# Attention in one adaLN block: groups two to six with keys per head and two heads in TensorE's row halves

## The chip, the cores and the metric

The kernel runs on all 8 NeuronCores of one Trainium2 chip. Each core computes 256 of the 2048 tokens; nothing is exchanged between cores. The metric is the device time of the slowest core in microseconds.

## The reference

The block (one batch, 2048 tokens, 128 channels) is a layer norm with shift and scale, attention with 16 heads of 64 dimensions, a gated residual, a second layer norm and a mixture of 8 experts of which each token takes 2:

```python
h = _layernorm(x, axis=-1) * (1 + ca) + sa
# attention
qkv = (X @ W_qkv).reshape(b, s, h, d, 3)          # h = 16 heads, d = 64
scores = jnp.einsum('bqhd,bkhd->bhqk', q, k) / scale
weights = jax.nn.softmax(scores, axis=-1)
attn = jnp.einsum('bhqk,bkhd->bqhd', weights, v)
x = x + ga * (attn.reshape(b, s, h * d) @ W_out)
h = _layernorm(x, axis=-1) * (1 + cb) + sb
x = x + gb * _L0_ffn_ref(h, L0_ffn_Wg, L0_ffn_W1, L0_ffn_W2, L0_ffn_W3)
```

## The kernel before

A core holds all 2048 normalised tokens, turned, as zt (channels on the partitions) and, unturned, as zv. It never forms keys or values: for each head the query is multiplied beforehand by the key weights, so that a score is a product of a "query in token space" (128 rows) with the normalised tokens. The first row of it is the constant channel; it carries the negative maximum of the query's scores, so that the exponential needs no bias.

Two heads make a group: 512 query columns (2 heads x 256 own tokens), 8 groups. A group has 8 steps (64 in all, s = 8g + t), each with 2 key tiles of 128 tokens. Operands are split in a high part (fp32r) and a low part, and a product is the sum of three: low x high, high x low, high x high. In a step of groups 1 to 6 stand, on TensorE:

- scores: 2 tiles x 3 products of 512 columns (lines 1404, 1407, 1408), into one pair of the four score banks;
- values of step s - 2 (LAG is 2): 4 high products (lines 1438, 1439) and 2 low ones (line 1448), accumulated over a group in one of two banks ACC, used in turn by groups;
- maxima for the group after: products of 128 queries with 512 keys (line 1277), each into one of two auxiliary banks AUX in turn. A group has 16 such units (4 query blocks x 4 key chunks), UNITS_BY_STEP says how many a step does. After the last unit the maxima are turned by TensorE (turn_maxima), negated by VectorE and sent by SP into row 0 of q_high;
- now and then a fill of the ACC bank that the group doesn't use (LATER by step, OUT_AT for the output): the next queries (q), key weights (bk), query-key weights (m), value weights (bv), value-output weights (vo), and twice a group the output of the group before (out, line 1350). later_fill lets each wait until the fill before it in the same bank was taken (wait_taken).

ScalarE does per step one exponential over two banks (line 767) and one cast to p_high (line 772), and then takes fills (take_later) and, at t = 2, the finished sums (line 744). VectorE does the reductions of the maxima (line 926), the low part of the probabilities p_low of step s - 1 (line 370; GpSimd for steps 1 to 5), the low parts of the queries (line 994), and the output: a reciprocal (line 956) and two additions (line 965). All queues are in order as written; DVE and ACT are these two engines in the rows.

Group 0 and group 7 do their steps in halves (products of 256 columns). While group 3's work runs, SP asks for the expert weights w1, w2, w3 once the last queries are filled; GpSimd scales and splits them (lines 545, 554, 558), and the first expert product (hidden_units, line 1516) waits for all splits. In the first microseconds TensorE runs idle products (line 1146, full, and line 1152, in two row halves of 64).

## Time and profile before

| | before |
|---|---|
| median of 3 runs | 277.85 us (277.80 to 277.92) |
| profiled execution | 277.72 us |
| span of its slowest core | 276.1 us (cores 274.9 to 276.1) |
| granted TensorE clock, mean | 1.000 on all cores |
| TensorE busy | 269.9 us, 98% |
| VectorE busy | 204.8 us, 74% |
| ScalarE busy | 175.7 us, 64% |
| GpSimd busy | 96.9 us, 35% |

The span is from the first to the last instruction of the core; some 1.6 us of the execution lie around it. A product's row lasts longer than the time it takes from the next one, since products are pipelined: the distance of the starts is what counts. An fp32 product stands in the trace as two records, an fp32r product as one.

### The profile page before, as it was taken

What the parts mean: (1) busy time and instruction counts of PE and PEld (TensorE: products, weight loads), DVE (VectorE), ACT (ScalarE), POOL (GpSimd) and SP (SyncE); (2) the same over time, 40 slices, a digit from 0 to 9 for tenths busy, and PEclk for the clock granted to TensorE, in tenths of its full rate; (3) what the DMA queues carried; (4) which work ended last, traced back from release to release, by engine and by line L of the source; (5) the groups of instructions that cost most, each with busy time, mean ns of one, the idle gap of its engine ahead of it and who ended that gap; (6) DMA issues with size and microseconds to landing.
All of it is one profiled execution on the core that took longest, in us unless ns stands there. A gap on an engine that the chain in (4) does not pass through costs nothing.

```text
span 276.1 us, 5289 instructions; the slowest of 8 cores (274.9 to 276.1 us)
## 1 busy us (share of the span) xinstructions
PE 269.9 (98%) x1503; PEld 233.0 (84%) x1503; DVE 204.8 (74%) x352; ACT 175.7 (64%) x221; POOL 96.9 (35%) x151
## 2 busy tenths in 40 slices
PE   7989999999999999999999999999999999999996
PEld 7768999998878888888888888888888889998886
DVE  4966967586868688868888899899978645475781
ACT  2595956467656766567656765666666777665761
POOL 6757395960020000000000699999600000024510
PEclk9999999999999999999999999999999999999999
DMA  6930000000000000000029100000000000000000
GB/s 148 291 80 0 2 0 2 1 0 2 0 0 4 0 0 4 0 0 2 0 108 311 42 0 0 2 0 1 4 0 0 1 2 0 2 0 4 0 1 21
DMA packets 3875, 7.17 MB, mean 26 GB/s; under 512 B 620, under 2 KB 2440, under 8 KB 3464
## 3 DMA queue, kind: packets, MB, share of 16 engines
q1 hardware_dynamic: 3560, 6.70, 8.6%
q8 instruction: 14, 0.23, 0.4%
q10 hardware_dynamic: 288, 0.13, 0.2%
q14 instruction: 13, 0.11, 0.1%
HBM read 6.69 MB, written 0.13 MB: 25 GB/s over the span
## 4 chain that ended last, share of the span: by engine, by line
PE 96%; ACT 1%; issue 1%; POOL 1%; ACTq 0%; POOLq 0%
PE psum L1407 11%; PE psum L1448 11%; PE psum L1404 11%; PE psum L1408 11%; PE psum L1438 11%; PE psum L1439 11%; PE psum L1277 10%; PE psum L1350 3%; PE psum L1146 3%; PE psum L1516 1%; PE psum L1519 1%; PE psum L1517 1%; PE psum L1535 1%; PE psum L1338 1%; PE psum L1173 1%; PE psum L1167 1%
## 5 line engine op out<-in xcount | busy, mean ns | idle before, releaser
L926 DVE TENSOR_REDUCE max_parts<-psum 128x1 f32<-128x512 f32 x128 | 87.0, 689 | 33.5 <-PE psum L1277 31.0
L767 ACT ACTIVATE probs<-psum 128x1024 f32<-128x1024 f32 x63 | 64.7, 1027 | 61.8 <-PE psum L1408 59.1
L370 DVE TENSOR_TENSOR p_low<-probs,p_high 128x1024 fp32r<-128x1024 f32 x58 | 74.7, 1287 | 10.3 <-ACT p_high L772 9.2
L772 ACT CAST p_high<-probs 128x1024 fp32r<-128x1024 f32 x63 | 66.2, 1051 | 8.8
L1404 PE MATMUL psum<-q_low,zt_high 128*128 128x512 f32 (+1 forms) x160 | 58.1, 363 | 0.0
L1407 PE MATMUL psum<-q_high,zt_high 128*128 128x512 f32 (+1 forms) x160 | 55.7, 348 | 0.0
L1408 PE MATMUL psum<-q_high,zt_low 128*128 128x512 f32 (+1 forms) x160 | 55.6, 348 | 0.0
L1438 PE MATMUL psum<-p_high,zv_high 128*128 128x512 f32 (+1 forms) x160 | 53.5, 347 | 0.0
L1439 PE MATMUL psum<-p_high,zv_low 128*128 128x512 f32 (+1 forms) x160 | 53.4, 347 | 0.0
L1277 PE MATMUL psum<-zt_high,q_high 128*128 128x512 f32 x128 | 51.3, 403 | 0.1
L1448 PE MATMUL psum<-p_low,zv_high 128*128 128x512 f32 (+1 forms) x160 | 40.5, 351 | 0.0
L1439 PEld LDWEIGHTS psum<-p_high,zv_low 128*128 128x128 f32 x160 | 30.2, 189 | 4.1
L1407 PEld LDWEIGHTS psum<-q_high,zt_high 128*128 128x128 f32 x160 | 30.2, 189 | 3.9 <-issue 0.2
L1408 PEld LDWEIGHTS psum<-q_high,zt_low 128*128 128x128 f32 x160 | 30.2, 189 | 3.9
L1438 PEld LDWEIGHTS psum<-p_high,zv_high 128*128 128x128 f32 x160 | 30.2, 189 | 3.9
L1404 PEld LDWEIGHTS psum<-q_low,zt_high 128*128 128x128 f32 x160 | 30.3, 189 | 3.3
L545 POOL TENSOR_TENSOR w<-w,gate_rows 128x256 f32<-128x256 f32 x8 | 7.7, 990 | 70.9 <-DMA w<-w_dram 70.9
L1448 PEld LDWEIGHTS psum<-p_low,zv_high 128*128 128x128 f32 x160 | 26.9, 189 | 4.3
L1277 PEld LDWEIGHTS psum<-zt_high,q_high 128*128 128x128 f32 x128 | 24.0, 188 | 4.8 <-issue 0.8
L558 POOL TENSOR_TENSOR w_low<-w,w_high 128x256 fp32r<-128x256 f32 x24 | 20.6, 862 | 0.0
L606 POOL TENSOR_TENSOR rstd<-newton,minus_half 128x1 f32<-128x1 f32 x2 | 2.1, 1060 | 48.8 <-DVE newton L1016 48.8
L554 POOL CAST w_high<-w 128x256 fp32r<-128x256 f32 x24 | 17.4, 729 | 0.1
(163 smaller groups left out, 311.7 us busy)
## 6 DMA issues: line engine op xcount, KB each, us to landing
w<-w_dram SPq DMA_DIRECT2D x3, 1024.0 KB, 10.3
x<-x_dram SPq DMA_DIRECT2D x4, 256.0 KB, 4.9
wv<-wv_dram SPq DMA_DIRECT2D x1, 512.0 KB, 9.0
wout_pairs<-wout_dram SPq DMA_DIRECT2D x2, 256.0 KB, 9.5
wmod<-wmod_dram SPq DMA_DIRECT2D x1, 256.0 KB, 6.6
wk<-wk_dram SPq DMA_DIRECT2D x1, 256.0 KB, 6.8
wq_t<-wq_t_dram SPq DMA_DIRECT2D x1, 256.0 KB, 7.5
wk<-wk_dram SPq DMA_DIRECT2D x1, 192.0 KB, 6.3
```

Of the source, the lines that this page charges most:

```text
L370: engine.tensor_tensor(p_low[:, s % SLOTS, :], probs[:, s % 2, :], p_high[:, s % SLOTS, :].bitcast(F32), ALU.subtract).then_inc(low_ok[by], 1)
L558: pool.tensor_tensor(low, w, high.bitcast(F32), ALU.subtract).then_inc(w_split, 1)
L767: act.activation(probs[:, s % 2, :], psum[:, SCORE + 2 * (s % 2):SCORE + 2 * (s % 2) + 2, :] .rearrange("p a n -> p (a n)"), ACT.Exp, scal ...
L772: act.copy(p_high[:, s % SLOTS, :], probs[:, s % 2, :]).then_inc(high_ok, 1)
L926: dve.tensor_reduce(max_parts[:, g % 2, n:n + 1], aux_bank(work), AX_X, ALU.max).then_inc(aux_taken, 1)
L1277: pe.matmul(aux_bank(work), q_high[:, col:col + P], zt_high[:, BANK * c:BANK * (c + 1)], start=True, stop=True).then_inc(aux_filled, 1)
L1404: pe.matmul(bank, zt_high[:, keys], step_queries(q_low, s), start=True, stop=False)
L1407: pe.matmul(bank, zt_high[:, keys], step_queries(q_high, s), start=False, stop=False)
L1408: ins = pe.matmul(bank, zt_low[:, keys], step_queries(q_high, s), start=False, stop=True)
L1438: pe.matmul(sums(s), zv_high[:, tile, :], high, start=(first_of_sums(s) and i == 0), stop=False)
L1439: pe.matmul(sums(s), zv_low[:, tile, :], high, start=False, stop=False)
L1448: ins = pe.matmul(sums(s), zv_high[:, tile, :], low, start=False, stop=(last_of_sums(s) and i == len(parts(s)) - 1))
```

## The change

For groups 2 to 6 (HEAD_GROUPS) keys are formed. A fill ("k", g, c) makes the keys of both heads of group g for 512 tokens: three products of 512 columns from kb (key weights with the modulation) and zt. ScalarE writes k_high, VectorE k_low. There are four such chunks a group, LATER puts one in the last place of every second step from step 3 to 41. Queries of these groups are plain head queries: three products of 256 columns a group, for two groups in one fill ("qq"), for group 6 beside the last key weights ("kb", 1). The weights q-times-k of these groups go, and so do their splits on GpSimd, which splits the query weights instead and zeroes the rows that carry the maxima.

Head 0 lies in rows 0 to 63, head 1 in rows 64 to 127. Scores are made by products of 64 rows and 256 columns in pairs, one in each row half of TensorE, each into its own bank: low x high, high x low, high x high, and a fourth that adds the negative maximum from a row of ones. Maxima are pairs of 64 rows and 512 columns into both AUX banks, and VectorE reduces both banks by one instruction. Steps of these groups run in twos (two_steps): pair of maxima, scores of both steps, pair of maxima, then values and fills; VectorE, ScalarE and the fills follow this order. In steps 5 to 15 (groups 0 and 1) the maxima for group 2 and 3 are already pairs, between the old full score products. Groups 0, 1 and 7 keep the old form. Row transfers of the maxima are two a group. The expert weights are asked for after step 45. The rest of the diff is buffers.

```diff
-UNITS_BY_STEP = [4, 2, 5, 3, 5, 5] + [3] * 2 + [2] * (STEPS - 8)
-OUT_AT, LAST_OUT_AT = (3, 6), (3, 5)
+UNITS_BY_STEP = [4, 2, 5, 3, 5, 7] + [2] * (STEPS - 6)
+OUT_AT, LAST_OUT_AT = (4, 6), (3, 5)
+HEAD_GROUPS = range(2, GROUPS - 1)
-LATER = {2: "q2", 3: "bk1", 4: "m2", 5: "bv0", 6: "bv1", 9: "vo0", 12: "q3", 13: "m3", 15: "q4", 16: "vo1", 17: "vo2",
-         20: "q5", 21: "q6", 23: "vo3", 24: "q7"}
+LATER = {1: ("kb", 0), 2: ("qq", 2), 4: ("bv", 0), 6: ("qq", 4), 8: ("vo", 0), 16: ("bv", 1), 24: ("vo", 1), 32: ("kb", 1),
+         40: ("vo", 2), 43: ("q", GROUPS - 1), 45: ("vo", 3)}
+LATER.update({STEPS_G * g - 13 + 2 * c: ("k", g, c) for g in HEAD_GROUPS for c in range(KEY_CHUNKS)})
...
@@ sync
-                if g == 4:
-
-                    sp.wait_ge(later_filled, later.index(("q", GROUPS - 1)) + 1)
+                if g == HEAD_GROUPS[-1]:
+
+                    sp.wait_ge(later_filled, later.index(("vo", GROUPS // 2 - 1)) + 1)
                     sp.dma_start(w1[:, :], W1).then_inc(ffn_in, 16)
...
@@ scalar
+            for s in range(STEPS - 1):
+                g, t = divmod(s, STEPS_G)
+                if by_heads(s):
+                    if t == LAG:
+                        take_sums(STEPS_G * g - 1)
+                    probabilities(s)
+                    if s % 2:
+                        take_fills(s - 1)
+                        take_fills(s)
+                    continue
...
@@ vector
+            def two_maxima(u):
+
+                g, b, c = unit_at(u)
+                work = ("pair", u)
+                dve.wait_ge(aux_filled, aux_no[work] + 1)
+                parts_of_heads = max_parts[:, g % 2, :].rearrange("p (h n) -> p h n", h=2)
+                dve.tensor_reduce(parts_of_heads[:, :, KEY_CHUNKS * b + c], psum[:, AUX:AUX + 2, :], AX_X, ALU.max).then_inc(aux_taken, 1)
+                block_maxima(g, u + 1, work)
...
+            def two_steps(s):
+
+                first, second, rest = two_steps_aux(s)
+                for work in first:
+                    take_aux(work)
+                low_part(dve, "dve", s - 1)
+                if by_heads(s - 1):
+                    for w in step_fills(s - 1):
+                        take_later(w)
+                for work in second:
+                    take_aux(work)
+                low_part(dve, "dve", s)
+                for work in rest[0:2]:
+                    take_aux(work)
+                for w in step_fills(s):
+                    take_later(w)
+                for work in rest[2:]:
+                    take_aux(work)
...
@@ tensor
+            def head_keys(bank, g, c):
+
+                at, keys = slice(P * (g - HEAD_GROUPS[0]), P * (g - HEAD_GROUPS[0] + 1)), slice(BANK * c, BANK * (c + 1))
+                return three_products(bank, [a[:, at] for a in (kb_high, kb_low)], (zt_high[:, keys], zt_low[:, keys]))
...
+                for h, rows in enumerate(HEAD_ROWS):
+                    ins = pe.matmul(psum[:, AUX + h, :], q_high[rows, col:col + P], k_high[rows, g % 2, BANK * c:BANK * (c + 1)],
+                                    start=True, stop=True)
+                ins.then_inc(aux_filled, 1)
...
+            def head_scores(s):
+
+                g, t = divmod(s, STEPS_G)
+                if t == 0:
+                    pe.wait_ge(later_dve, later_dve_takes.index(queries_of(g)) + 1)
+                if t % 2 == 0:
+                    pe.wait_ge(later_dve, later_dve_takes.index(("k", g, t // 2)) + 1)
+                pe.wait_ge(expd, s - 1)
+                at = BANK * g
+                for i in range(2):
+                    keys = slice(P * (2 * t + i), P * (2 * t + i + 1))
+                    for n, (w, q) in enumerate(((k_low[:, g % 2, keys], q_high[:, at:at + OWN]), (k_high[:, g % 2, keys], q_low[:, low_cols(g)]),
+                                                (k_high[:, g % 2, keys], q_high[:, at:at + OWN]), (ones_r, q_high[:, at + OWN:at + BANK]))):
+                        if i == t == 0 and n == 3:
+                            pe.wait_ge(row_in, rows_landed(g))
+                        for h, rows in enumerate(HEAD_ROWS):
+                            ins = pe.matmul(psum[:, SCORE + 2 * (s % 2) + h, OWN * i:OWN * (i + 1)], w[rows, :], q[rows, :],
+                                            start=(n == 0), stop=(n == 3))
+                ins.then_inc(scored, 1)
...
+            def two_steps(s):
+
+                first, second, rest = two_steps_aux(s)
+                for work in first:
+                    aux_fill(work)
+                head_scores(s)
+                head_scores(s + 1)
+                for work in second:
+                    aux_fill(work)
+                for n in range(2):
+                    values_high(s + n - LAG)
+                    for work in rest[2 * n:2 * n + 1]:
+                        aux_fill(work)
+                    values_low(s + n - LAG)
+                    for work in rest[2 * n + 1:2 * n + 2]:
+                        aux_fill(work)
+                    for work in step_fills(s + n):
+                        later_fill(work)
```

## Rows read from the trace of the kernel before

**Rows 1.** The page, part 1: busy time and share of the span.
```profile
PE 269.9 (98%) x1503; PEld 233.0 (84%) x1503; DVE 204.8 (74%) x352; ACT 175.7 (64%) x221; POOL 96.9 (35%) x151
```

**Rows 2.** Busy time by stretch, from steps 16, 32, 48 to 56.
```profile
core 4: us, PE busy (x) PEld busy (x) DVE busy (x) ACT busy (x) POOL busy (x), PEclk, DMA share, GB/s
89.50:147.74 58.24, 58.24 (x275) 48.51 (x274) 45.97 (x69) 37.74 (x41) 0.00 (x0) 1.00 0.09 28
147.74:200.47 52.73, 52.73 (x243) 43.62 (x242) 46.87 (x64) 34.25 (x34) 43.69 (x56) 1.00 0.10 31
200.47:225.46 24.99, 24.99 (x122) 20.91 (x121) 18.03 (x26) 17.11 (x17) 0.00 (x0) 1.00 0.00 1
```

**Rows 3.** Timeline, ScalarE (start, us, operation): exponential of step 56.
```profile
225.46 1.03 ACT L767 ACTIVATE probs<-psum 128x1024 f32<-128x1024 f32 x1 [0.58 <-PE psum L1408]
```

**Rows 4.** Timeline, all engines, in a step of group 3.
```profile
133.58 0.39 PE L1408 MATMUL psum<-q_high,zt_low 128*128 128x512 f32 x1
...
134.12 1.03 ACT L767 ACTIVATE probs<-psum 128x1024 f32<-128x1024 f32 x1 [1.44 <-PE psum L1408]
...
135.29 1.05 ACT L772 CAST p_high<-probs 128x1024 fp32r<-128x1024 f32 x1
...
136.98 0.39 PE L1277 MATMUL psum<-zt_high,q_high 128*128 128x512 f32 x1
...
137.21 0.39 PE L1438 MATMUL psum<-p_high,zv_high 128*128 128x512 f32 x1
...
137.48 0.69 DVE L926 TENSOR_REDUCE max_parts<-psum 128x1 f32<-128x512 f32 x1 [0.22 <-PE psum L1277]
```

**Rows 5.** Groups of instructions by form: count, busy us, mean ns, idle before.
```profile
L926 DVE TENSOR_REDUCE max_parts<-psum 128x1 f32<-128x512 f32 x128 | 87.0, 689 | 33.5 <-PE psum L1277 31.0 <-DVE y L965 1.9
L370 DVE TENSOR_TENSOR p_low<-probs,p_high 128x1024 fp32r<-128x1024 f32 x58 | 74.7, 1287 | 10.3 <-ACT p_high L772 9.2 <-DVE y L965 0.7 <-PE psum L1448 0.4
...
L994 DVE TENSOR_TENSOR q_low<-psum,q_high 128x512 fp32r<-128x512 f32 x6 | 4.1, 690 | 3.5 <-ACT q_high L726 3.5
...
L736 ACT COPY w_vo<-psum 128x512 f32<-128x512 f32 x4 | 2.4, 588 | 0.9 <-PE psum L1338 0.9
```

**Rows 6.** Timeline, TensorE: 256-column products, 128-column fp32 ones, an output fill.
```profile
52.22 0.64 PE L1448 MATMUL psum<-p_low,zv_high 128*128 128x256 f32 x4
...
52.80 1.06 PE L1167 MATMUL psum<-cmat_v,wv 128*128 128x128 f32 x8
...
131.74 0.61 PE L1350 MATMUL psum<-w_vo,u_sb 128*128 128x129 f32 x4
```

**Rows 7.** Timeline, VectorE takes that output fill.
```profile
132.46 0.17 DVE L956 RECIPROCAL rden<-psum 128x2 f32<-128x2 f32 x1
...
132.80 0.61 DVE L965 SCALAR_TENSOR_TENSOR y<-psum,rden,y 128x128 f32<-128x128 f32 x2 [0.17 <-DVE rden L956]
```

**Rows 8.** Timeline: TensorE waits for a copy of ScalarE.
```profile
12.48 0.37 ACT L639 COPY qk<-psum 128x256 f32<-128x256 f32 x1 [0.32 <-PE psum L1173]
...
12.99 1.10 PE L1179 MATMUL psum<-a_own,qk 128*128 128x256 f32 x4 [0.16 <-ACT qk L639]
```

**Rows 9.** Timeline in narrow windows, TensorE: full idle products, then row halves.
```profile
7.72 0.45 PE L1146 MATMUL psum<-ones,ident 128*128 128x128 f32 x2
...
8.11 0.38 PE L1152 MATMUL psum<-ones,ident 64*128 64x128 f32 x2
...
8.11 0.49 PE L1152 MATMUL psum<-ones,ident 64*128 64x128 f32 x4
...
8.11 0.71 PE L1152 MATMUL psum<-ones,ident 64*128 64x128 f32 x8
```

**Rows 10.** Timeline: first weight request, last split of GpSimd, first expert product.
```profile
140.23 0.39 SPq L427 DMA_DIRECT2D w<-w_dram  x1
...
196.31 1.44 POOL L558 TENSOR_TENSOR w_low<-w,w_high 128x256 fp32r<-128x256 f32 x2
...
251.26 0.47 PE L1516 MATMUL psum<-w_high,h_high 128*128 128x512 f32 x1
```

More of the change, by code:

```diff
@@ L264, in step_aux, with by_heads, two_steps_aux @@
             return work
+        def by_heads(s):
+            return s // STEPS_G in HEAD_GROUPS
+        def two_steps_aux(s):
+            first, second = step_aux(s), step_aux(s + 1)
+            halves = [[w for w in work if w[0] == "pair"] for work in (first, second)]
+            return halves[0], halves[1], [w for w in first + second if w[0] != "pair"]
         aux = [("max", u) for u in range(START_UNITS + EARLY_UNITS)] + [("turn", 0)]
         for s in range(STEPS):
-            aux += [work for work in step_aux(s) if work not in aux]
+            if not by_heads(s):
+                aux += [work for work in step_aux(s) if work not in aux]
+            elif s % 2 == 0:
+                aux += [work for part in two_steps_aux(s) for work in part]
         aux_no = {work: n for n, work in enumerate(aux)}
-        ring = [work for work in aux if work != ("turn", 0)]
+        aux_takes = [work for work in aux if work[0] != "turn"]
+        aux_banks, aux_before, last_in, singles = {}, {}, {}, 0
+        for n, work in enumerate(work for work in aux if work != ("turn", 0)):
+            if n < START_UNITS:
+                banks = (START_AUX[n % len(START_AUX)],)
+            elif work[0] == "pair":
+                banks = (AUX, AUX + 1)
+            else:
+                banks = (AUX + singles % 2,)
+                singles += 1
+            aux_banks[work] = banks
+            aux_before[work] = [last_in[bank] for bank in banks if bank in last_in]
+            last_in.update({bank: work for bank in banks})
         def unit_at(u):
             g, n = divmod(u, UNITS_G)
+            if g in HEAD_GROUPS:
+                return g, QT * (n % 2) + n // 2 % QT, n // 2 // QT
             h, n = divmod(n, UNITS_H)
@@ L340, in build_program, with queries_of, low_cols, rows_landed @@
         later_act_takes = [work for work in later if work[0] != "out"]
-        later_dve_takes = [work for work in later if work[0] in ("out", "q")]
+        later_dve_takes = [work for work in later if work[0] in ("out", "q", "qq", "kb", "k")]
+        def queries_of(g):
+            if g not in HEAD_GROUPS:
+                return ("q", g)
+            return ("kb", 1) if g == HEAD_GROUPS[-1] else ("qq", g - g % 2)
+        def low_cols(g):
+            at = sum(OWN if n in HEAD_GROUPS else BANK for n in range(g))
+            return slice(at, at + (OWN if g in HEAD_GROUPS else BANK))
+        def rows_landed(g):
+            return 16 * sum(2 if n in HEAD_GROUPS else 1 for n in range(1, g + 1))
         def sums(s):
@@ L1294, in aux_fill @@
                     maximum(work[1])
+                elif work[0] == "pair":
+                    two_maxima(work[1])
                 else:
@@ L1371, in _ @@
             maximum(7)
-            bank = fill("m1")
-            query_key_weights(bank, range(2, 4)).then_inc(filled, 1)
             maximum(8)
```

328 lines of the change are left out of this document (212 added, 116 removed).

## The prediction

> **What bounds the kernel now.** I read the page's busy shares first, then the clock by core, then the stretches of the attention loop, then the queues of one step. TensorE is busy for 98% of the span [rows 1], and in the three stretches that hold groups 2 to 6 it is busy for every microsecond of 135.96, at full clock, while VectorE has 110.87 of them and ScalarE 89.09 [rows 2]. The stretches are cut where ScalarE starts its exponential of step 16, 32, 48 and 56, one row for each; that of step 56 stands in [rows 3]. So today the sum of product times is the time, and VectorE has some 18% of slack. Within a step, fifteen products of 512 columns go from 133.58 to 136.98, 0.227 us each [rows 4].
>
> **Lags that I use.** VectorE starts on a maximum 0.50 us after its product starts (136.98, 137.48), 0.27 after the product's slot ends. ScalarE starts an exponential 0.54 us after the last score product starts, 0.31 after its slot; the cast begins 0.14 after the exponential, and the two take 1.03 and 1.05 [rows 4]. When TensorE waits for ScalarE (copy ends at 12.85, product at 12.99), the next product is 0.14 late, and its weights are loaded in the open; I take 0.1 for the release and 0.1 for the weights [rows 8].
>
> **What the change takes from and gives to TensorE (groups 2 to 6, 40 steps).** Removed: scores 40 x 6 x 0.227 = 54.5; maxima 80 x 0.227 = 18.2; key, weight and query fills of these groups some 7.0 (per group one 128-column fp32 product, two records of 0.112; one 256-column fp32 product, 0.45; six 256-column products of 0.12) [rows 4, 6]. Together 79.7. Added: 8 pairs of 256 columns per step, 320 x 0.119 = 38.1; 40 pairs of 512, 9.1; 20 key chunks of three products, 13.6; the new weight and query fills 2.9. Together 63.7, if the two halves of a pair really run at once. The trace has one place with 64-row products: the eight records at 8.11. Two start together (0.38 for x2), and four pairs take 0.71 in all: after the first pair 0.11 per pair [rows 9]; full products of the same kind cost 0.112 each [rows 6]. So I take a pair at the price of one product.
>
> **The mode switch.** The last full record starts at 7.72 + 0.45 - 0.27 = 7.90, the first half at 8.11, 0.1 more than the usual step; the second pair comes 0.49 - 0.27 = 0.22 after the first, 0.1 more again: 0.2 for going to halves; I take 0.12 for going back (below 0.35, a drain plus an open load of weights, above zero) [rows 9]. There are 20 round trips in groups 2 to 6, and 11 in steps 5 to 15, where a pair of maxima stands between full score products: 31 x 0.32 = 9.9. The Trainium skill says that changing the tiling mode drains TensorE ("TensorEngine Tiling (Array Packing)", Key Properties); the rows agree, and by the rule alone the sum would be the same. TensorE's own sum is 79.7 - 63.7 - 9.9 = 6.1 us less.
>
> **What this does to the handshakes.** This is where I expect the time to go. Before, maxima use two auxiliary banks in turn, and fills have steps between them. After, a pair fills both banks, each two-step up to step 41 carries a key chunk K in its last place, and a fill still waits until the one before it in the accumulator's other bank was taken (wait_taken in later_fill). I follow the three queues through one group. VectorE: a 512-column subtraction 0.69, a 1024-column one 1.22 to 1.29; a maximum over one bank 0.69, so over two banks 1.22 (as for the subtraction), 1.38 at most [rows 5]. Its order in a two-step is fixed: reduce pair 1, low part of s-1, low part of the last K (0.69), reduce pair 2, low part of s, then the output fill OUT: reciprocal 0.17, gap, two additions, 0.95 in all until released [rows 7].
> From the two-step's start TensorE does: switch and pair 1 to 0.43, scores to 2.33, pair 2 to 2.56, switch, then values of s-2 from 2.68 (0.91 high, 0.45 low) to 4.04, a fill, values of s-1, K. VectorE is at 0.70, 1.92, 3.14, 3.83, 5.05, 6.27. ScalarE ends its four operations at 6.14. Nothing of this could start earlier in the next round, since it hangs on pair 1.
> - Steps 0,1 of a group: the fill is VO or BV (0.9, eight records of 0.112 or as many columns) [rows 6]. ScalarE copies it (0.59) [rows 5] only after both casts, at 6.73; K waits for that, 6.92 to 7.60. TensorE alone would need 7.0.
> - Steps 2,3: the values of the new group's first step go into the bank that K used; they wait for its low part, 3.83, and start at 4.03 instead of 2.68. End 7.43 (alone 6.1).
> - Steps 4,5: the turn of the maxima waits for both reductions (5.2), and K waits for OUT, which VectorE takes after the low part of s and the negation (0.27): released 7.65, K to 8.5 (alone 6.55; OUT is four records, 0.4 [rows 6]).
> - Steps 6,7: K waits for OUT again: 7.27 + lag, end 8.15 (alone 6.45).
> The four make 31.7 us for groups 2 and 3 each, 32.5 for group 4 (its fill kb is taken by ScalarE and then VectorE, 0.8 more). Group 5 has one K: 7.6 + 7.5 + 8.6 (VO waits for OUT) + 6.75 = 30.4. Group 6 has no K and no pairs; its ten single maxima come after the low part of s, which waits for the cast: 6.75 + 6.75 + 7.3 + 5.3 = 26.1.
> Against [rows 2]: groups 2 and 3, 63.4 for 58.24, +5.2; groups 4 and 5, 62.9 for 52.73, +10.2; group 6, 26.1 for 24.99, +1.1. The numbers of the walk are good to about 0.4 per two-step, 20 of them, so 8 either way, a little more upwards with 1.38 reductions and dearer switches; the range of the likeliest case is 287 to 304.
>
> **The rest.** Groups 0 and 1 stay on the old order; a K chunk's low part is taken a step later and holds nobody. Products: seven K come (+4.8) and other fills go (-3.4), 22 maxima run as 11 pairs (-2.5), 11 round trips of the mode (+3.5): +2.4. The start loses one fill and widens another: -0.4. SP issues two small row transfers a group for one, a group ahead of use: nothing. GpSimd splits the query weights and zeroes rows, some 1.8 more, ahead of a first low part that waits anyway: nothing. The expert weights are asked for at the end of step 45: before, issue at 140.23 and split done at 197.75 [rows 10], 57.5 us. After, from step 45 to the first expert product lie 6.75 + 26.1 + 27.5 (the last from 225.46 less 1.7 to 251.26 [rows 3, 10]) = 60: just covered; if group 6 ran faster, up to 1 us would show.
> Sum: 16.5 + 2.4 - 0.4 = +18.5 on the profiled execution's 277.7, which stands 0.1 under the median: 296.
>
> **Rivals.**
> 1. TensorE stays the bound (faster): the stalls dissolve, because VectorE's two-bank reduction is cheaper than two single ones and the takes come before TensorE is back. For it: TensorE has always been the bound here, and VectorE's work per group (about 25.7) is under TensorE's 26. Against: the chain of pair 1, five VectorE operations, OUT and K is serial, 8.1 us, and decides from where it is longer than TensorE's 6.1 to 6.5. Price: -6.1 (in which the start's 0.4 lies), and the expert weights' wait of 1: 271 to 273. Chance 0.2.
> 2. Only OUT stalls; the waits at steps 0 to 3 vanish (0.6 + 1.35 per group, 4 groups, 8 in all): 288, and with cheaper lags 280. Chance 0.12.
> 3. The halves don't run at once for these operands: scores cost 16 x 0.119 per step, 1.9 more per two-step, with the chain behind them partly beside it, some +6 per group: 320 to 325. [rows 9] speak against it, for fp32 and 128 columns. Chance 0.05.
>
> The Trainium skill warns that tiling speeds up TensorE but not the emptying of PSUM, which may become the bound ("TensorEngine Tiling (Array Packing)", PSUM Bottleneck). That is my forecast's direction; its price here comes from the walk.
>
> **How the numbers follow.** Forecast 0.63 (287 to 304), rival 2 0.12, rival 1 0.20, rival 3 0.05. The predicted time is 296. The range 271 to 304 takes in rivals 1 and 2 and leaves out rival 3 and the tails, some 0.15; the likeliest case alone is 287 to 304. This kernel's measurement can tell about 0.2% from no change, 277.3 to 278.4. Faster 0.20, same 0.02, slower 0.78.
>
> **What would show it.** Right: TensorE's busy share falls to about 90% in groups 2 to 5 with idle time ahead of the first value product of a group's steps 2,3, of the turn, and of K, released by VectorE; two-steps of 7.4 to 8.5 us. Pairs of score products start within 10 ns of each other and 0.12 apart. Wrong: TensorE's queue without gaps and two-steps near 6.3 (rival 1); score products 0.12 apart singly (rival 3); or a two-bank reduction far from 1.22, which moves every chain twice.

## The result and the profile after

The changed kernel takes 306.61 us (median of 4 runs, 305.55 to 307.79), the kernel before 277.85: ratio 1.104, 95% interval 1.098 to 1.109. Slower, by 28.8 us; the forecast was 296 with a range up to 304. The direction was right, the size was not, and the time lies outside the range. All medians are of executions in the chip's fast state; one of the kernel before (314.1 us) and one of run u1 below (310.6) fell in the slow state, in which cores show a lower granted clock, and are left out.

The page of the profile after, part 1, answers [rows 1] (profiled execution 306.22 us, span 304.6):

```profile
PE 274.8 (90%) x1932; PEld 224.7 (74%) x1932; DVE 206.8 (68%) x332; ACT 180.8 (59%) x236; POOL 94.0 (31%) x151
```

TensorE went from 98% to 90% of the span. It is busy for 4.9 us more than before; the other 23.6 are time in which it stands still. The stretches that answer [rows 2] (steps 16 to 32, 32 to 48, 48 to 56) say the same:

```profile
96.17:161.84 65.67, 57.80 (x442) 45.05 (x440) 45.96 (x57) 39.12 (x45) 0.00 (x0) 0.97 0.00 1
161.84:225.16 63.32, 55.93 (x438) 43.53 (x436) 44.72 (x60) 38.38 (x45) 0.00 (x0) 1.00 0.09 26
225.16:252.44 27.28, 24.62 (x191) 19.68 (x188) 19.78 (x28) 16.78 (x17) 20.21 (x27) 1.00 0.17 60
```

TensorE is busy for 138.35 us of the three, no longer without gaps but with 17.9 of standing still. (Busy time is not TensorE's own sum of the forecast: a row counts with its full length, so it covers the first part of a wait behind it.) Of the groups by form, the two of VectorE that matter are the two-bank maxima and the low part of the keys:

```profile
L1052 DVE TENSOR_REDUCE max_parts<-psum 128x2 f32<-128x1024 f32 x40 | 48.9, 1222 | 34.0 <-PE psum L1475 33.8 <-DVE y L1085 0.2
...
L1131 DVE TENSOR_TENSOR k_low<-psum,k_high 128x512 fp32r<-128x512 f32 x20 | 13.7, 686 | 7.6 <-ACT k_high L820 7.6
```

The account of the 28.5 us of span, on core 4, cut at the first exponential of each group:

| stretch | before | after | difference | forecast |
|---|---|---|---|---|
| start to group 0 | 27.70 | 26.41 | -1.3 | -0.4 |
| groups 0 and 1 | 61.80 | 69.76 | +8.0 | +2.4 |
| groups 2 and 3 | 58.24 | 65.67 | +7.4 | +5.2 |
| groups 4 and 5 | 52.73 | 63.32 | +10.6 | +10.2 |
| group 6 | 24.99 | 27.28 | +2.3 | +1.1 |
| group 7 and tail | 50.64 | 52.16 | +1.5 | 0 |

Two-steps of groups 2 and 3, from exponential to exponential, are 7.65 (8.13 in group 2), 7.47, 8.88 and 7.93, where the walk had 7.6, 7.43, 8.5 and 8.15. In the text below they go by t, the first of their two steps within the group: t = 0, 2, 4 and 6. The waits that the walk forecast stand in TensorE's queue of groups 2 and 3 (core 4): the key chunk behind the output, the first values of a group behind a key chunk, and the turn of the maxima behind the reductions.

```profile
127.43 0.47 PE L1354 MATMUL psum<-zt_high,kb_low 128*128 128x512 f32 x1 [0.93 <-DVE y L1085]
...
138.83 0.68 DVE L1131 TENSOR_TENSOR k_low<-psum,k_high 128x512 fp32r<-128x512 f32 x1
...
139.77 0.47 PE L1664 MATMUL psum<-p_high,zv_high 128*128 128x512 f32 x1 [1.12 <-ACT p_high L861]
...
148.75 0.27 PE L1488 MATMUL psum<-ident,max_q 128*4 128x128 f32 x1 [1.37 <-DVE max_parts L1052]
```

At 139.77 the profile names ScalarE's cast, which happens to end then, but the values of two steps before don't need it; the low part of the key chunk ends just ahead, and x2 below shows that it is what they wait for. TensorE around the border of such a two-step (timeline, group 3):

```profile
152.00 0.39 PE L1354 MATMUL psum<-zt_high,kb_high 128*128 128x512 f32 x1
152.32 0.50 PE L1475 MATMUL psum<-k_high,q_high 64*128 64x512 f32 x2
152.65 0.28 PE L1634 MATMUL psum<-q_high,k_low 64*128 64x256 f32 x2
152.77 0.28 PE L1634 MATMUL psum<-q_low,k_high 64*128 64x256 f32 x2
...
154.54 0.47 PE L1475 MATMUL psum<-k_high,q_high 64*128 64x512 f32 x2
154.94 0.50 PE L1664 MATMUL psum<-p_high,zv_high 128*128 128x512 f32 x1
155.28 0.40 PE L1665 MATMUL psum<-p_high,zv_low 128*128 128x512 f32 x1
```

A pair of score products stands as one row of x2 in 0.28 us, as long as a single product, and the next pair comes 0.12 later: the halves run at once.

### The profile page after: what moved, and what is told of

Read it like the earlier page. It is cut to its first block, busy times and chain, and to the rows that moved or that the text cites. A ratio compares the mean times of both kernels' runs of the same rounds, so it can differ in the third digit from the quotient of the medians.

```text
span 304.6 us, 6276 instructions; the slowest of 8 cores (302.2 to 304.6 us)
## 1 busy us (share of the span) xinstructions
PE 274.8 (90%) x1932; PEld 224.7 (74%) x1932; DVE 206.8 (68%) x332; ACT 180.8 (59%) x236; POOL 94.0 (31%) x151
## 4 chain that ended last, share of the span: by engine, by line
PE 48%; issue 16%; DVE 11%; POOL 9%; ACT 7%; DMA 6%; SPq 1%; DVEq 0%; ACTq 0%; POOLq 0%
PE psum L1354 5%; PE psum L1674 5%; PE psum L1664 5%; PE psum L1634 5%; POOL w_high L638 5%; DMA w<-w_dram 4%; PE psum L1665 4%; PE psum L1475 4%; DVE max_parts L1052 4%; ACT probs L856 3%; POOL w L629 2%; ACT p_high L861 2%; PE psum L1610 2%; DMA x<-x_dram 2%; DVE p_low L438 2%
## 5 line engine op out<-in xcount | busy, mean ns | idle before, releaser
L1052 DVE TENSOR_REDUCE max_parts<-psum 128x2 f32<-128x1024 f32 x40 | 48.9, 1222 | 34.0 <-PE psum L1475 33.8
L1043 DVE TENSOR_REDUCE max_parts<-psum 128x1 f32<-128x512 f32 x48 | 32.0, 687 | 7.3 <-PE psum L1462 6.8
L1610 PE MATMUL psum<-q_low,zt_high 128*128 128x256 f32 (+1 forms) x80 | 26.6, 333 | 0.0
L1613 PE MATMUL psum<-q_high,zt_high 128*128 128x256 f32 (+1 forms) x80 | 24.5, 306 | 0.0
L1614 PE MATMUL psum<-q_high,zt_low 128*128 128x256 f32 (+1 forms) x80 | 24.4, 304 | 0.0
L1634 PE MATMUL psum<-q_high,k_low 64*128 64x256 f32 x160 | 23.1, 285 | 0.0
L1634 PE MATMUL psum<-q_low,k_high 64*128 64x256 f32 x160 | 22.6, 279 | 0.0
L1634 PE MATMUL psum<-q_high,k_high 64*128 64x256 f32 x160 | 22.6, 279 | 0.0
L1634 PE MATMUL psum<-q_high,ones_r 64*128 64x256 f32 x160 | 22.3, 275 | 0.0
L1475 PE MATMUL psum<-k_high,q_high 64*128 64x512 f32 x80 | 19.7, 483 | 2.8 <-DVE max_parts L1052 1.5
```

Of the source, the lines that this page charges most:

```text
L1043: dve.tensor_reduce(max_parts[:, g % 2, n:n + 1], aux_bank(work), AX_X, ALU.max).then_inc(aux_taken, 1)
L1052: dve.tensor_reduce(parts_of_heads[:, :, KEY_CHUNKS * b + c], psum[:, AUX:AUX + 2, :], AX_X, ALU.max).then_inc(aux_taken, 1)
L1475: ins = pe.matmul(psum[:, AUX + h, :], q_high[rows, col:col + P], k_high[rows, g % 2, BANK * c:BANK * (c + 1)], start=True, stop=True)
L1610: pe.matmul(bank, zt_high[:, keys], step_queries(q_low, s), start=True, stop=False)
L1634: ins = pe.matmul(psum[:, SCORE + 2 * (s % 2) + h, OWN * i:OWN * (i + 1)], w[rows, :], q[rows, :], start=(n == 0), stop=(n == 3))
```

## The experiments

My theory after the result: TensorE waits for VectorE in a serial chain (a pair of maxima into both auxiliary banks, reduction, low parts, output, key chunk), in groups 0 and 1 as well. Rivals: TensorE's own queue is longer than I summed, by mode switches or because the halves don't overlap as assumed; or the loss lies in the tail. Every run was taken beside runs of the kernel before (277.7 to 277.9).

| run | us | ratio to before, 95% |
|---|---|---|
| x1 output early | 308.01 | 1.102 to 1.114 |
| x2 key's low part first | 302.33 | 1.087 to 1.091 |
| x3 heads in turn | 307.14 | 1.104 to 1.108 |
| x4 four orders | 295.01 | 1.061 to 1.064 |
| y1 pairs later | 310.48 | 1.116 to 1.119 |
| y2 fills later | 315.89 | 1.135 to 1.139 |
| y3 root first | 306.73 | 1.101 to 1.105 |
| y4 all | 303.49 | 1.091 to 1.094 |
| z1 switches, one run | 318.38 | |
| z2 half reduction | 296.59 | 1.063 to 1.070 |
| z3 x4, caught-up pairs, root | 293.02 | 1.048 to 1.058 |
| z4 caught-up pairs, root | 304.82 | 1.092 to 1.100 |
| u2 low part doubled | 308.81 | 1.110 to 1.114 |
| u1 z3, first fills later | 291.69 | 1.049 to 1.054 |

### x1: the output fill is taken ahead of the low part

```diff
@@ vector, two_steps
                 for work in second:
                     take_aux(work)
+                early = [w for w in step_fills(s) if second and w[0] == "out"]
+                for w in early:
+                    take_later(w)
                 low_part(dve, "dve", s)
...
```

> VectorE takes the output fill OUT right after the second pair's reduction, ahead of the low part of s, in the two-steps that hold two pairs. Theory (each two-step's time is the chain pair, reductions, low parts, OUT, key chunk): the two-steps at t = 6 of groups 2, 3 and 4 fall from 7.93 us by the 1.2 of one low part to about 6.8; those at t = 4 (8.88) stay, since there the output fill itself waits on TensorE behind the turn, which waits for both reductions; the whole is 3.3 us shorter, 306.6 to 303.3. Rival (these waits are not what sets the end, for instance because TensorE or ScalarE is late anyway): no change.

303.3 was expected, and the whole did not move (the intervals overlap). The two-steps of t = 6 went from 7.93 to 7.02, near the 6.8 expected, but those of t = 4 from 8.88 to 9.56 and 9.7 (group 4: 9.25 to 9.91), which takes most of it back. On TensorE and VectorE, in t = 4 of group 3:

```profile
146.94 0.27 PE L1492 MATMUL psum<-ident,max_q 128*4 128x128 f32 x1 [1.39 <-DVE max_parts L1052]
...
147.61 0.61 PE L1562 MATMUL psum<-w_vo,u_sb 128*128 128x129 f32 x4
...
148.32 0.17 DVE L1076 RECIPROCAL rden<-psum 128x2 f32<-128x2 f32 x1 [1.63 <-PE psum L1562]
```

TensorE makes the output only after the turn, and the turn waits 1.39 us for VectorE's reduction; VectorE, asked for the output first, now stands still for 1.63. The place of a take pays only where what it takes is already made.

### x2: the key's low part ahead of that of the probabilities

```diff
@@ vector, two_steps
-                low_part(dve, "dve", s - 1)
                 if by_heads(s - 1):
                     for w in step_fills(s - 1):
                         take_later(w)
+                low_part(dve, "dve", s - 1)
```

> VectorE takes the low part of the last key chunk ahead of the low part of s - 1. Theory: the two-steps at t = 2 of groups 2 to 5 fall from 7.47 to about 6.25 us, since the first values of a new group wait for the chunk's bank; the others keep their length (the sum up to the second reduction is the same); 4.9 us in all, 301.7. Rival (the exponential of s + 1, which waits for that low part, becomes late instead): no gain, or two-steps at t = 2 above 7 us.

302.33 (301.7 expected): the take of the step before, a key chunk's low part, stands ahead of p_low now (no output falls in these steps). The two-steps of t = 2 fell from 7.47 to 6.31, the rest stood. The wait of the new group's first values for k_low, which the prediction had (start at 4.03 instead of 2.68), is shown, and 6.3 is within 0.2 of the forecast's 6.1 for TensorE alone.

### x3: the heads' products in turn

```diff
@@ tensor, head_scores
-                    for n, (w, q) in enumerate(...):
-                        if i == t == 0 and n == 3:
-                            pe.wait_ge(row_in, rows_landed(g))
-                        for h, rows in enumerate(HEAD_ROWS):
+                    for h, rows in enumerate(HEAD_ROWS):
+                        for n, (w, q) in enumerate(...):
+                            if i == t == h == 0 and n == 3:
+                                pe.wait_ge(row_in, rows_landed(g))
```

> The products of 64 rows stand in another order: four of one head, then four of the other, so that neighbours are mostly in the same row half. Same products, same sums. Theory (the two halves run at once when they are neighbours): TensorE needs 16 slots of 0.119 us a step for 8, 1.9 us more a two-step, of which the waits hide about half where a key chunk is gated: +3.4 us in groups 2 to 5 each and +3.2 in group 6, 306.6 to about 323. Rival (each product is priced alone, and the rows halves' gain was elsewhere): no change. With overlap only at each change of head: between.

The time stood, where 323 was expected (no two-step of groups 2 to 5 moved by more than 0.13). I had taken it for a way to switch the overlap off; it isn't one. TensorE in the same two-step (core 4):

```profile
153.32 0.39 PE L1634 MATMUL psum<-q_high,k_low 64*128 64x256 f32 x2
153.44 0.39 PE L1634 MATMUL psum<-q_low,k_high 64*128 64x256 f32 x2
...
154.14 0.28 PE L1634 MATMUL psum<-q_high,ones_r 64*128 64x256 f32 x1
154.14 0.28 PE L1634 MATMUL psum<-q_high,k_high 64*128 64x256 f32 x1
...
155.09 0.38 PE L1634 MATMUL psum<-q_high,ones_r 64*128 64x256 f32 x2
155.21 0.51 PE L1475 MATMUL psum<-k_high,q_high 64*128 64x512 f32 x2
```

Now a row of x2 lasts 0.39, two products of 0.28 a slot apart, and at 154.14 different steps of the sum start at the same moment: each half takes its own products from the queue. The sixteen pairs still take 1.89 us (153.32 to 155.21), the same as in the changed kernel (152.65 to 154.54). The Trainium skill says that tiles operate independently ("TensorEngine Tiling (Array Packing)", Key Properties); this trace agrees. So rival 3 of the prediction is excluded by the rows, not by this run.

### x4: four orders at once

```diff
@@ tensor, two_steps: a lone turn behind the high values of s - 1
+                at = 2 if len(rest) == 1 else 0
                 for n in range(2):
                     values_high(s + n - LAG)
-                    for work in rest[2 * n:2 * n + 1]:
+                    for work in rest[max(2 * n - at, 0):max(2 * n + 1 - at, 0)]:
                         aux_fill(work)
@@ scalar: the fill of s - 1 between the exponential and the cast of s
-                    probabilities(s)
+                    probabilities(s, (lambda: take_fills(s - 1)) if s % 2 else (lambda: None))
                     if s % 2:
-                        take_fills(s - 1)
                         take_fills(s)
@@ vector: as in x1 and x2
```

> Four orders at once: OUT taken early as in x1, the key chunk's low part first as in x2, the turn of the maxima on TensorE after the high values of s - 1 instead of s - 2, and ScalarE takes the even fill between the exponential and the cast of s + 1. Theory: two-steps at t = 0, 2, 4, 6 go from 7.65, 7.47, 8.88, 7.93 to about 7.0, 6.2, 7.1, 6.9; with group 5's first two -16 us in all, 290.6; groups 0, 1, 6 and 7 unchanged. Rival (the stalls move on to the next wait, for instance the exponentials): less than half of that.

295.01, 11.6 us less than the changed kernel, 16 expected. Two-steps of group 3: 7.18, 6.31, 7.95, 7.02 for 7.65, 7.47, 8.88, 7.93. Most of what is missing is in t = 4, which was to be 7.1. VectorE and TensorE there, in group 2 on core 1:

```profile
114.88 1.23 DVE L438 TENSOR_TENSOR p_low<-probs,p_high 128x1024 fp32r<-128x1024 f32 x1 [0.24 <-DVE y L1085]
...
116.03 0.27 DVE L1067 TENSOR_SCALAR neg_max<-psum 4x128 fp32r<-4x128 f32 x1
...
116.55 0.49 PE L1479 MATMUL psum<-k_high,q_high 64*128 64x512 f32 x2 [0.62 <-DVE neg_max L1067]
```

The negation stands behind p_low, and the next pair needs the bank it reads. The 11.6 comes from orders alone, with no instruction less: it is the chain, not the work.

### z2: half the reduction

```diff
@@ vector, two_maxima
-  dve.tensor_reduce(..., psum[:, AUX:AUX + 2, :], AX_X, ALU.max)
+  dve.tensor_reduce(..., psum[:, AUX:AUX + 2, 0:HALF], AX_X, ALU.max)
```

> The changed kernel, where each pair's reduction on VectorE reads only the first 256 columns of each of the two auxiliary banks (the other half of the keys is left out of these maxima). TensorE's work is the same; VectorE's reduction should fall from 1.22 to about 0.69. If VectorE's serial chain is what sets the two-steps, they fall by about 1.06 each down to TensorE's own 6.3 to 7.1 (7.65 to 7.0, 7.45 to 6.4, 8.88 to 7.8, 7.93 to 6.9), and groups 0 and 1 by about 1: the whole by about 15, to 291.5. If TensorE's queue with its mode switches sets them, nothing moves: 306.6.

296.59, 10.0 less, 15 expected. The same TensorE work, and VectorE's group now reads

```profile
L1052 DVE TENSOR_REDUCE max_parts<-psum 128x2 f32<-128x512 f32 x40 | 27.5, 687 | 36.5 <-PE psum L1475 36.5
```

Two-steps of group 3: 7.65, 6.93, 7.82, 7.59. A reduction is 0.535 shorter. So the chain through the reductions sets t = 2, by one reduction (-0.53: the key chunk's low part stands behind one), and t = 4, by two (-1.06: the turn waits for both); it is part of t = 6 (-0.33), and doesn't touch t = 0 of group 3, where 7.65 stands to the digit. (In group 2, t = 0 falls from 8.13 to 7.65.) x4 took 0.47 off that 7.65; of its four edits only ScalarE's early copy bears on it, since x1 and x2 alone left it at 7.64 to 7.69 and no turn lies there. Groups 0 and 1 gave 1.0 and 0.7. Both causes of the walk are shown, VectorE's chain directly and ScalarE's copy at t = 0 by this elimination.

### z1: the mode switch by itself

```diff
@@ tensor, two_maxima, once, ahead of the first pair of step 24
...
+                    for _ in range(8):
+                        full()
+                    for _ in range(8):
+                        halves()
+                    for _ in range(8):
+                        full()
+                        halves()
```

> A measurement of the mode switch by itself: the changed kernel with a block of products put ahead of the first pair of maxima of group 3, whose results are overwritten: 8 full products of 128 rows and 512 columns, 8 pairs of 64 rows and 512 columns (one in each half), then 8 times a full product and a pair in turn, all of the maxima's kind. Full products and pairs should each go 0.227 us apart. The round in turn is 0.454 plus a round trip of the mode: 0.77 if it costs the 0.32 of the prediction (0.2 in, 0.12 out), 0.92 if it costs the 0.47 that the two-steps of the changed kernel suggest (0.19 in, 0.28 out), 0.45 if the mode is free. The block adds 10 to 11 us to the whole.

```profile
126.73 2.01 PE L1475 MATMUL psum<-zt_high,q_high 128*128 128x512 f32 x8
128.67 2.12 PE L1478 MATMUL psum<-zt_high,q_high 64*128 64x512 f32 x16
130.72 0.49 PE L1475 MATMUL psum<-zt_high,q_high 128*128 128x512 f32 x1
131.14 0.50 PE L1478 MATMUL psum<-zt_high,q_high 64*128 64x512 f32 x2
131.57 0.50 PE L1475 MATMUL psum<-zt_high,q_high 128*128 128x512 f32 x1
...
136.78 0.50 PE L1475 MATMUL psum<-zt_high,q_high 128*128 128x512 f32 x1
137.21 0.51 PE L1478 MATMUL psum<-zt_high,q_high 64*128 64x512 f32 x2
```

(In this kernel L1475 is the full product.) From 131.57 to 136.78 lie six rounds, 0.868 each; less two products of 0.227 that leaves 0.41 for a round trip, equal both ways (0.42 and 0.43 from start to start, 0.2 over 0.227). The prediction's 0.2 in is right, its 0.12 out is 0.08 too low: 31 round trips at 0.41 are 12.7 for 9.9. Where TensorE waits anyway this costs nothing.

### y1: every pair a step later

```diff
-UNITS_BY_STEP = [4, 2, 5, 3, 5, 7] + [2] * (STEPS - 6)
+UNITS_BY_STEP = [4, 2, 5, 3, 5, 5] + [2] * (STEPS - 6)
...
```

> The changed kernel with one number of the plan different: step 5 does five units instead of seven, so that every pair of maxima comes one step later (steps 6 to 46 instead of 5 to 45), and each group's turn too. If the loss in group 0 is a handshake of the pair (it needs both auxiliary banks empty behind five single maxima, and TensorE stands still for the reductions), group 0 falls from 37.4 to about 35 us (the step from exponential 5 to 6 from 7.93 to about 5.5), the two-steps of t = 4 lose the turn (8.88 to about 8.3) and those of t = 6 get it (7.93 to about 8.4), and the whole comes to some 304. If the pairs cost by themselves (mode switches and work), moving them by a step leaves group 0 plus group 1 at 69.8 and the whole at 306.6.

Group 0 fell by 1.9 to 35.40, with exponentials 5 and 6 now 5.88 apart for 7.91: that part as expected. The whole, for which 304 was expected, rose by 3.9, since group 7's turn and singles moved too: the last two-step of group 5 takes 9.60 for 6.83, that of group 6 7.9 to 9.2 for 5.8, and from exponential 56 to the end it is 51.6 to 55.4 for 50.7 to 52.2. The stall in step 6 of the changed kernel, VectorE and then TensorE on core 4:

```profile
49.41 0.69 DVE L1043 TENSOR_REDUCE max_parts<-psum 128x1 f32<-128x512 f32 x1 [0.23 <-PE psum L1462]
...
51.17 1.23 DVE L1052 TENSOR_REDUCE max_parts<-psum 128x2 f32<-128x1024 f32 x1 [0.80 <-PE psum L1475]
52.31 0.68 DVE L1131 TENSOR_TENSOR k_low<-psum,k_high 128x512 fp32r<-128x512 f32 x1
```

```profile
50.56 0.51 PE L1475 MATMUL psum<-k_high,q_high 64*128 64x512 f32 x2 [1.26 <-DVE max_parts L1043]
52.76 0.50 PE L1475 MATMUL psum<-k_high,q_high 64*128 64x512 f32 x2 [0.79 <-DVE max_parts L1052]
54.85 0.27 PE L1488 MATMUL psum<-ident,max_q 128*4 128x128 f32 x1 [0.69 <-DVE max_parts L1052]
```

A single maximum needs one free bank; a pair needs both, so it waits for the last of the five singles, the next pair for the first, and the turn for that: 1.26 + 0.79 + 0.69 = 2.74 of the 3.0 that this step lost against the kernel before (7.93 for 4.93).

### y2: fills taken a step later in groups 0 and 1

```diff
@@ vector, groups 0 and 1
+                    if n == 1 and s >= 1:
+                        for w in late_fills(s - 1):
+                            take_later(w)
...
```

> The changed kernel, where in groups 0 and 1 VectorE takes the low part of a fill (queries, key weights, keys) a step later than now: behind the low part of the probabilities of the next step, instead of at the end of its own step, where it waits for ScalarE's copy. If this wait holds the maxima queued behind it and so TensorE, group 0 falls by about 1 us (step 2 to 3 from 5.68 to about 4.8) and group 1 by about 1 (from 32.45), the whole to some 304.8. If the wait is covered, nothing moves: 306.6.

Late are the fills that aren't an output. The result is the opposite of the expected 304.8: +9.3. Exponentials 2 and 3 came closer (5.68 to 4.94, as expected), but exponentials 7 to 8 and 8 to 9 lost 1.3 each, 12 to 13 and 14 to 15 lost 1.8 and 1.3, and 10 and 11 lie 7.6 apart for 3.4. There the values of group 1's first step go into the bank whose last fill, the key chunk of step 9, has its low part taken behind the low part of that step's probabilities; on core 3 TensorE stands still for 2.42 us ahead of these values. Part of the loss is the granted clock, 0.60 in the 4 us behind that wait. The late take put waits where none had been.

### y3: the root ahead of the last split

```diff
@@ gpsimd (second_root now stands ahead of this)
             for n in range(len(pieces) + 1):
+                if n == len(pieces) - 1:
+                    second_root(0)
...
-            second_root(0)
             gate_keys(0)
```

> The changed kernel, where GpSimd computes the root of the first tile's second norm ahead of its last piece of splitting the expert weights, instead of behind all of them. If the root queued behind the splits is what TensorE waits for in the tail, its 1.1 us wait ahead of the turned rows goes and the whole falls by 1.0 to 1.2, to 305.5. If the splits themselves are what the expert products wait for, the wait moves to the first expert product and nothing is gained, or 0.6 is lost: 306.6 to 307.2.

The median stood at 306.73, where 305.5 was expected, though the tail did what was expected. In the changed kernel, on core 4:

```profile
273.46 2.42 POOL L642 TENSOR_TENSOR w_low<-w,w_high 128x256 fp32r<-128x256 f32 x2
...
276.08 0.58 POOL L690 TENSOR_TENSOR rstd<-newton,minus_half 128x1 f32<-128x1 f32 x1 [0.20 <-POOL w_low L642]
276.77 0.35 DVE L973 TENSOR_SCALAR xn<-y,mv,rstd 128x128 f32<-128x128 f32 x1 [1.49 <-POOL rstd L690]
...
277.26 0.30 PE L1738 MATMUL psum<-ident,xn 128*128 128x128 f32 x1 [1.12 <-DVE xn L973]
```

In y3, on core 3, GpSimd has the root before the last pieces and TensorE has no wait at its turned rows:

```profile
272.27 1.54 POOL L627 TENSOR_TENSOR rstd<-newton,minus_half 128x1 f32<-128x1 f32 x1 [3.96 <-DVE newton L1182]
273.77 0.39 POOL L645 CAST w_high<-w 128x256 fp32r<-128x256 f32 x1
274.12 1.89 POOL L649 TENSOR_TENSOR w_low<-w,w_high 128x256 fp32r<-128x256 f32 x2
```

From exponential 56 to the end, cores 3 and 4 take 51.97 and 52.16 in the changed kernel and 50.78 and 50.81 in y3, some 1.3 less; in y3 all eight cores lie between 50.6 and 50.9. Core 1 had 50.67 already: its splits had ended when its root was asked for. The metric is the slowest core, and in y3's profile that one, core 0, lost 1.5 in group 0 (38.96 for 37.44), with a mean granted clock of 0.994.

### y4: everything together

```diff
@@ x4, y1, y2 and y3, and in VectorE's two_steps
+                if len(rest) == 1:
+                    take_aux(rest[0])
                 low_part(dve, "dve", s)
...
```

> All together: the four orders of x4 (output fill taken early, output before the key chunk's low part, turn late, ScalarE's early fill), pairs one step later, the negation of the maxima ahead of the low part of its step, fills later in groups 0 and 1, root ahead of the last split. If the losses are separate handshakes and add up, from the 295.0 of x4: group 0 -2.4, fills -1.5, the turn leaves t = 4 and costs nothing in t = 6 (3 groups, 0.8 each, -2.4; the last -0.5), root -1.2: about 287. If TensorE's own work comes next as the bound (two-steps of 6.3 are the floor), it stays above 289. In neither case is it faster than the kernel before.

303.49, where 287 to 289 was expected: the parts don't add, it is 8.5 worse than x4. Group 1 lost 8.0 by y2's late fills, group 5 1.8 by y1's. The turn left t = 4 (7.95 to 7.09) and cost t = 6 the same and more (7.02 to 8.14), even with the negation first: about 1 us wherever it stands.

### z4 and z3: the pair moved, and caught up in step 19

```diff
-UNITS_BY_STEP = [4, 2, 5, 3, 5, 7] + [2] * (STEPS - 6)
+UNITS_BY_STEP = [4, 2, 5, 3, 5, 5] + [2] * 13 + [4] + [2] * (STEPS - 20)
...
-            return halves[0], halves[1], [...]
+            return halves[0], halves[1][:1], halves[1][1:] + [...]
```

> The changed kernel with the last two edits alone: five units in step 5 with the second pair in step 19, and the root ahead of the last split. Group 0 35.4 instead of 37.4, group 2 up by 0.5 to 1.2, tail -1.3: 304.2. If a lower clock falls on some core in group 0 again, as on one core after another so far, 305.5.

> The four orders of x4 (295.0), the root of the second norm ahead of the last split, and step 5 with five units: every pair from step 5 on a step later, until step 19 does two and the old places are reached again, so that the turns of groups 3 to 7 stand where they were. From 295.0: group 0 -1.9 as in y1, root -1.3 on the cores where it showed, the second pair of step 19 costs 0.5 to 1.2 there: 292.8. If what group 0 gives comes back in group 2, 293.8 or more.

z4 304.82 (304.2 expected): group 0 35.4, group 2 33.2 for 32.4. z3, the same on x4, 293.02 (292.8 expected): group 0 -1.9, the two-step of step 18 +1.0, the tail's wait gone.

### u2: one more instruction at each early key chunk

```diff
@@ vector, take_later
+                    if what == "k" and (n, work[2]) < (3, 3):
...
+                        dve.tensor_reduce(extra[:, at:at + 1], bank, AX_X, ALU.max)
                     for low, high, whole_part in pieces:
```

> The changed kernel, where VectorE does for each of the seven key chunks of steps 3 to 15 (groups 0 and 1) one more instruction of the same length (a maximum over the same 512 columns, whose result nobody reads) ahead of the chunk's low part: one suspected cost, doubled. If a chunk's low part holds nobody, as the prediction had it, nothing moves: 306.6, group 0 at 37.3 and group 1 at 32.45. If it stands in VectorE's chain, each of the seven adds 0.5 to 0.69: group 0 (chunks of steps 3, 5, 7) +1.4 to 2, group 1 (9, 11, 13, 15) +2 to 2.8, the whole 310 to 311.4.

308.81, +2.2: between the two. Group 0 rose by 0.4, group 1 by 1.2, and the first two-step of group 2, behind step 15's chunk, by 0.6. Step by step on core 0, exponentials 10 to 11 went from 3.38 to 3.98 and 13 to 14 from 5.34 to 5.95, full steps of 0.6; 8 to 9 stood at 4.31. One wait is seen by name, on TensorE:

```profile
72.99 0.47 PE L1668 MATMUL psum<-p_high,zv_high 128*128 128x512 f32 x1 [0.35 <-DVE k_low L1135]
```

So 0.69 more at a key chunk's low part goes through in full at three of the seven chunks, by 0.1 to 0.3 at two and not at all at the others: three have no cover left. That is not yet a price of the low part itself. In the changed kernel, without the doubling, no wait of TensorE in groups 0 and 1 is released by a k_low (the five waits that it has there stand in the next section); what the low parts cost by delaying the reductions behind them was not taken away in any run.

### u1: the best version

```diff
@@ z3, and y2's late take for the fills of steps 1 and 2 alone
+                return [w for w in step_fills(s) if w[0] != "out"] if s in (1, 2) else []
```

> The version z3 (293.0), and in group 0 VectorE takes the low parts of the fills of steps 1 and 2 (key weights, queries) behind the low part of the next step's probabilities, but those of no later step. In y2, where all fills up to step 15 were late, the step from exponential 2 to 3 fell from 5.68 to 4.94 and the loss came from step 6 on. If the two parts are apart, group 0 falls by 0.7 and nothing comes back: 292.3. If the late take of step 2 is paid for by the key chunk of step 3, 293.0 to 293.7.

291.69 (292.3 expected): group 0 34.6 for 35.4, nothing given back in the other groups; between the medians of z3 and this lies 1.3, and the intervals overlap, so the whole time doesn't tell the two apart. It is 14.9 better than the changed kernel and still 14.0 worse than the one before. Its groups 2 to 6 take 30.3, 28.4, 29.3, 28.8 and 27.4; before they took 30.7, 27.5, 26.2, 26.5 and 25.0.

## Why the prediction was wrong in size

**Right.** A pair costs one product (0.117 to 0.12 from start to start; sixteen of them 1.89 us). The two-bank reduction takes 1222 ns, forecast 1.22. The loss lies in handshakes with VectorE and ScalarE (x2, x4, z2), at the places named: k_low ahead of the first values, the copy of VO or BV, the turn, the output. The walk gives 31.7 for group 3 and measures 31.93; groups 4 and 5 give +10.2 and measure +10.6; 8.13 in the first two-step of group 2 is 8.16 in the kernel before. Rival 1 (271 to 273) needed the chain to dissolve; z2 shows that even with half the reduction it doesn't. The Trainium skill warns that the emptying of PSUM may become the bound when tiling speeds TensorE up ("TensorEngine Tiling (Array Packing)", PSUM Bottleneck). The trace agrees: TensorE stands still for 17.9 us in the three stretches, and halving the reductions of the two banks gives 10.0 back (z2).

**The step that failed: "Groups 0 and 1 stay on the old order; a K chunk's low part is taken a step later and holds nobody" (+2.4, measured +8.0).** This is 5.6 of the 10.0 us of span that are missing. I summed TensorE's products there and did not walk the queues as in groups 2 to 6, so that VectorE's hold on TensorE stood at nothing. What the runs showed in its place: of the 69.76 us on core 4 TensorE is busy for 65.29 and stands still for 4.47 (before: 61.67 of 61.80, 0.13). These are five waits, each released by a reduction of maxima; three stand in y1's rows (2.74), the other two are

```profile
31.50 0.69 DVE L1131 TENSOR_TENSOR kb_low<-psum,kb_high 128x512 fp32r<-128x512 f32 x1 [1.11 <-ACT kb_high L814]
...
33.05 0.47 PE L1462 MATMUL psum<-zt_high,q_high 128*128 128x512 f32 x1 [0.87 <-DVE max_parts L1043]
...
84.21 0.27 PE L1488 MATMUL psum<-ident,max_q 128*4 128x128 f32 x1 [0.86 <-DVE max_parts L1052]
```

The low part of a fill is taken at the end of its own step, not later (as the vector queue is written), and the reductions queue behind it: at 31.50 VectorE waits 1.11 for ScalarE's copy of the key weights. Each wait answers to an edit: the 0.87 goes when the fills of steps 1 and 2 are taken later (u1: 0.75 off group 0), of the 2.74 behind the five singles 1.9 goes when the pair is moved (y1, z4), and shorter reductions take 1.7 off the two groups (z2). With the first two edits groups 0 and 1 come to 67.1 (u1), 2.7 less. The other 1.2 of the 5.6 lies in TensorE's busy time, +3.6 for the forecast's +2.4; 11 round trips of the mode at 0.09 more each (z1) would make 1.0 of it. That a key chunk's low part "holds nobody" is literally so for TensorE's own waits; whether it matters through the reductions queued behind it stays open (u2).

**Smaller terms.** Groups 2 and 3: +7.4 for +5.2. The first two-step of group 2 takes 8.13 instead of 7.6 (0.5), t = 4 8.88 instead of 8.5 (0.4 twice), t = 6 7.93 instead of 8.15 (0.2 less, twice), and on core 4 alone the clock costs 1.3 (below). Group 4: 32.97 for 32.5, with t = 4 9.25 instead of 8.5. Group 6: 27.3 for 26.1; its third two-step takes 7.7 to 8.2 instead of 7.3, its fourth 5.8 instead of 5.3, and its second 6.8 to 7.4 depending on the core. The tail: +1.5 for 0. "Just covered" (60 against 57.5) counted the weights' splits against the first expert product, which was near the truth, and overlooked that the second norm's root is queued behind them on GpSimd and is needed earlier; y3 shows its 1.3. The switch back: 0.2 for 0.12, which is 2.8 over 31 trips at most, and less where TensorE waits anyway. The start gave 0.9 more than forecast on core 4; starts of one kernel differ among cores by more than that (26.47 to 27.70 before), so nothing is to be read from it.

**The range.** Its 8 us either way were 0.4 for each of 20 two-steps. On core 4, but for the 1.3 of the lower clock, 16 of the 20 kept to that; the first of group 2, t = 4 of group 4 (9.25 for 8.5) and the last two of group 6 did not. No bound was put on the 16 steps of groups 0 and 1 at all, which were given one number.

## What to carry to other kernels

Where a change makes one engine's product cheaper, walk the queues of every stretch that it touches, also those that "stay on the old order": the largest miss here sat in the steps that got a handful of new operations, not in the forty that were rewritten. Two buffers that were used in turn and are now filled together lose their overlap: whoever fills them waits for the whole of the emptying. An order can cost as much as work (11.6 us without an instruction less), but a take may only be moved ahead of work that is made by then, and a gain in one stretch has to be checked against what it pushes into the next.

## What was not expected of the hardware

- The two row halves are separate queues (x3): with four products of one half ahead of four of the other the two-steps of groups 2 to 5 moved by at most 0.13 us.
- The round trip of the mode is 0.41 us for 512-column products, the same in both directions.
- The clock. In the changed kernel some cores fall to TensorE's lower level of 1.2 GHz for a few microseconds. On core 4 (columns as in [rows 2], PEclk third from the end):

```profile
114.00:116.00 2.00, 0.61 (x4) 0.39 (x4) 2.00 (x3) 0.92 (x2) 0.00 (x0) 0.97 0.00 0
116.00:118.00 2.00, 2.00 (x8) 1.81 (x7) 0.82 (x4) 1.04 (x1) 0.00 (x0) 0.50 0.00 1
118.00:120.00 2.00, 2.00 (x7) 1.58 (x7) 0.53 (x2) 0.00 (x0) 0.00 (x0) 0.68 0.00 1
120.00:122.00 2.00, 2.00 (x26) 1.59 (x27) 1.01 (x1) 0.61 (x2) 0.00 (x0) 1.00 0.00 0
```

TensorE had been busy for 0.61 of 2.00 us before the fall. The two-step there takes 10.20 us on core 4 and 8.88 on the others: 1.3 us, and since the slowest core counts and one or another core has a mean clock of 0.994 or less in nearly every execution of the changed kernels, stalls cost a little more than their length. In the kernel before TensorE stands still for 0.13 us in all from the first exponential to that of step 56, and its clock stays at 1.000.
